# Own rows of the third gather loaded two chunks ahead, a mixed tile order and a two-step x2 in the cosine stage

## The chip, the cores and the metric

The kernel runs on one core of a Trainium2 chip. Its time is the device time of one execution in microseconds (us), and the number compared is the median over runs. TensorE (PE in the profile) does matmuls and transposes, VectorE (DVE) and ScalarE (ACT) work on whole tiles, GpSimd (POOL) issues the indirect transfers, which gather or scatter one row per partition by an index, and SyncE (SP) issues the direct transfers, in the order of its program.

## The reference

Four graph layers run on 100000 nodes with 64 features and 50000 edges (src, dst), the edges sorted by dst. After each layer comes x = layernorm(x + layer(x)).

```python
def sage_conv(x, edge_index, W_l, b_l, W_r):
    sums = jax.ops.segment_sum(x[src], dst, num_segments=n)
    mean = sums / jnp.maximum(cnt, 1.0)[:, None]
    return mean @ W_l.T + b_l + x @ W_r.T
# layer 0: two sage_conv with a leaky relu between, the result divided by its length
# layer 1: Wh = h @ W + b; per edge a cosine similarity sim of Wh[row] and Wh[col],
#          split in its positive and negative part, times an edge weight;
#          scale * (coeff[0] * prop_pos + coeff[1] * prop_neg + coeff[2] * Wh)
# layer 2: attention per edge with 4 heads, normalised over the edges of one row, summed per row
# layer 3: combined = concat([x, mean of x[src] over dst]); combined @ W + b
x = _layernorm(x + layer(x))
```

## The kernel before

An edge is a slot: the 50000 edges are padded to 128 partitions with 392 columns each, and a chunk is 28 columns (G), so a pass over all edges has 14 chunks (NCH). Nodes are held as 125 partitions with 800 rows each, in 50 tiles of 16 columns. The program is a list of stages, each with its own buffers and semaphores, and at the end of a stage all engines meet. In order of time: sort and plan, the first mean, a scatter of its rows, the second mean ("second_"), a second plan, the cosine layer ("cosine_"), the attention heads, the third rows, the last mean ("last_").

`mean_phase` serves three stages. For each chunk, VectorE runs a prefix chain over the 28 columns (one column at a time, in two halves, L1645), divides the sums (L1650), TensorE turns the rows and multiplies by the weights (L1535, L1545), and VectorE adds the bias (L1660). The row buffer has three slots (B = 3); TensorE raises `rows_used` when a chunk's rows have been turned. In "second_", which holds the program's third gather, GpSimd gathers the neighbours' rows from h1n (L1485), SP loads the slots' own rows from h1s (L1421), and x0 (L1424), which is added to the result further on; x0 has two buffers and `x0_used` counts their uses. For the chunk before, the same iteration of VectorE sums squares that ScalarE made (L1672, L1585), scales by the length, adds x0, takes statistics and writes scale and shift (L1694, L1695); ScalarE then normalises in 28 activations (L1597), and SP stores the output twice (L1435, L1437). Beside this, `NodeSecond` handles 19 node tiles ("second_ns_"). In "last_" both halves of the rows come by direct loads (L1418, L1421).

SP's loop in that stage, for t = 0 to 14, runs: the transfers of the node tiles of this share; the store of the output of chunk t-1, which waits for ScalarE; the store of the sums of chunk t, which waits for VectorE's chain; then the loads of chunk t+1. Chunks 0 and 1 are loaded ahead of the loop.

`cosine_phase` works on 14 chunks too: two gathers per chunk on GpSimd (L1906, L1910), turning and projecting on TensorE with 14 copies on ScalarE, and on VectorE the messages with a chain and statistics (L2016 to L2056), and the scale and shift of the chunk before (L2063 to L2068). ScalarE makes x2 of the chunk before from z, scale and shift in 28 activations (L1981). Beside this, `RowsThird` ("cosine_tl_") takes 28 tiles of slots (128 x 14 rows) and 50 tiles of nodes (125 x 16 rows), all slot tiles first. One step e of it works on four tiles at once: it loads tile e+1, turns and projects e, takes the statistics of e-1, roots and scales e-2 and e-3, writes tile e-3 on ScalarE (16 activations for nodes, L869; 28 for slots, L866 and L869) and stores e-4 (once for nodes, twice for slots). A buffer of the written tile is free again when the stores of the tile two before have landed. The 81 steps are shared out over the 14 chunks, half of a chunk's steps before the scales (`early`) and half after them (`late`).

Of the kernel before, what the change touches and what calls it, by code (L numbers as in the profile page):

```python
# [61 lines left out]
def need(engine, sem, value):  # L62

    if value > 0:
        engine.wait_ge(sem, value)
# [676 lines left out]
class RowsThird:  # L742
# [4 lines left out]

    def __init__(self, nc, m, ctx, slot_tiles, node_tiles):
        self.m = m
        self.tiles = [("slots", i) for i in slot_tiles] + [("nodes", i) for i in node_tiles]  # L750
        self.count = len(self.tiles)
        self.events = self.count + 3
        S, R = m.slots, self.R
        self.x1_slots, self.x2_slots, self.x3_slots = slots(m.x1t[0:S, :]), slots(m.x2t[S:2 * S, :]), slots(m.x3t[0:S, :])
        self.x1_nodes, self.x3_nodes = lanes(m.x1t[S:, :]), lanes(m.x3t[S:, :])
        sem, sb = ctx.sem, ctx.sb
        self.x_in = [sem(f"tl_x_in{i}") for i in range(3)]
        self.kept = [sem(f"tl_kept{i}") for i in range(2)]
        self.turned, self.copied, self.multiplied, self.added = (
            sem("tl_turned"), sem("tl_copied"), sem("tl_multiplied"), sem("tl_added"))  # L760
        self.var_ready, self.rooted, self.var2_ready, self.rooted2, self.scale_ready, self.x3_ready, self.step = (
            sem("tl_var_ready"), sem("tl_rooted"), sem("tl_var2_ready"), sem("tl_rooted2"), sem("tl_scale_ready"),
            sem("tl_x3_ready"), sem("tl_step"))
        self.xt = sb("tl_xt", [P, 3, K, D])
        self.y, self.x3t = sb("tl_y", [P, R, K, D]), sb("tl_x3t", [P, 2, K, D])
        self.x2t = sb("tl_x2t", [P, 2, 14, D]) if slot_tiles else None
        self.st = sb("tl_st", [P, K, nc.vector.BN_STATS_DIM])
        self.mdif = sb("tl_mdif", [P, K])
        self.msum, self.var, self.r1, self.r2, self.scale, self.shift, self.shift1 = (
            sb(f"tl_{n}", [P, R, K]) for n in ("msum", "var", "r1", "r2", "scale", "shift", "shift1"))  # L770
        self.tcp = sb("tl_tcp", [P, 2, 4 * P])
        self.ps_t = [ctx.bank(f"tl_ps_t{i}") for i in range(2)]
        self.ps_o = [ctx.bank(f"tl_ps_o{i}") for i in range(2)]
# [578 lines left out]
def mean_phase(nc, m, name, kind, source_tables, beside=None):  # L1352
# [10 lines left out]
    with Phase(nc, name) as ctx:  # L1363
# [49 lines left out]
        def _(sp):  # L1413
            def load(c):
                h = c % B
                if last:
                    need(sp, rows_used, c - B + 1)
                    sp.dma_start(rows[:, h, :, 0:D], slots(m.xsrc)[:, chunk(c), :]).then_inc(own_in[h], DMA)  # L1418
                if not first:
                    need(sp, rows_used, c - B + 1)  # L1420
                    sp.dma_start(rows[:, h, :, D:2 * D], own_dram[:, chunk(c), :]).then_inc(own_in[h], DMA)  # L1421
                if second:
                    need(sp, x0_used, c - 1)
                    sp.dma_start(x0[:, c % 2, :, :], x0_dram[:, chunk(c), :]).then_inc(x0_in[c % 2], DMA)  # L1424

            def keep_sums(c):
                sp.wait_ge(scan, G * (c + 1) + 1)
# [20 lines left out]
            if not first:  # L1448
                for c in range(AHEAD):
                    load(c)  # L1450
            for t in range(NCH + 1):
                if beside is not None and t < NCH:
                    for e in share(head.events, t, NCH):
                        head.sync(sp, e)
                if 0 <= t - 1 and not last:
                    keep(t - 1)
                if t < NCH:
                    keep_sums(t)
                if not first and t >= 1 and t - 1 + AHEAD < NCH:
                    load(t - 1 + AHEAD)  # L1460
            if first:
                sort.sync_store(sp)
            for h in range(2):
# [366 lines left out]
def cosine_phase(nc, m, node_tiles):  # L1830
# [6 lines left out]
    with Phase(nc, "cosine_") as ctx:  # L1837
# [118 lines left out]
        def _(act):  # L1956
# [16 lines left out]
                act.activation(scale[:, c % 2, 0:cols], var[:, 0:cols], ACT.Sqrt, bias=m.eps[:, 0:1], scale=1.0 / D  # L1973
                               ).then_inc(lane_rooted, 1)

            def normalise(c, to, z_tile, cols):
                act.wait_ge(scale_ready, c + 1)
                if c < NCH:
                    need(act, x2_kept[c % 2], DMA * (c // 2))
                for j in range(cols):  # L1980
                    ins = act.activation(to[:, j, :], z_tile[:, j, :], ACT.Identity,  # L1981
                                         bias=shift[:, c % 2, j:j + 1], scale=scale[:, c % 2, j:j + 1])
                ins.then_inc(x2_ready, 1)

            for c in range(NCH):
                for e in early(c):
                    tail.scalar(act, e)
                if c >= 1:
                    root(c - 1, G)
                for q in range(T):  # L1990
                    act.wait_ge(turned, T * c + q + 1)
                    need(act, projected, T * c + q - 1)
                    act.copy(turned_rows[:, (T * c + q) % 2, :], ps_t[(T * c + q) % 2][:, 0:QC * P]).then_inc(copied, 1)
                    if q:
                        copy_projection(c, q - 1)
                copy_projection(c, T - 1)
                for e in late(c):
                    tail.scalar(act, e)
                lengths(c)
                if c >= 1:  # L2000
                    normalise(c - 1, x2m[:, (c - 1) % 2, :, :], z[:, (c - 1) % 2, :, :], G)
            root(NCH - 1, G)
            normalise(NCH - 1, x2m[:, (NCH - 1) % 2, :, :], z[:, (NCH - 1) % 2, :, :], G)
            root(NCH, 1)
            normalise(NCH, fix_x2, fix_z, 1)

        @block.vector
        def _(vec):
# [48 lines left out]
                done.did(ins)  # L2057
                deviation(vec, done, st[:, 0:cols, :], msum[:, 0:cols], mdif[:, 0:cols], var[:, 0:cols]).then_inc(var_ready, 1)

            def scales(c, cols):  # L2060
                sc = scale[:, c % 2, 0:cols]
                vec.wait_ge(lane_rooted, c + 1)
                done.did(vec.reciprocal(sc, sc))  # L2063
                if c < NCH:
                    done.did(vec.tensor_tensor(sc, sc, m.b_last[:, chunk(c)], ALU.mult))
                else:
                    done.did(vec.tensor_tensor(sc, sc, m.b_ends[:, 0:1], ALU.mult))
                vec.scalar_tensor_tensor(out=shift[:, c % 2, 0:cols], in0=msum[:, 0:cols], scalar=-0.5, in1=sc,  # L2068
                                         op0=ALU.mult, op1=ALU.mult).then_inc(scale_ready, 1)

            vec.memset(prod[:, :, :], 0.0).then_inc(xs_zero, 1)
            vec.memset(bound[:, :], 0.0).then_inc(scan, 1)
            vec.wait_ge(padded, DMA)
            for c in range(NCH):
                for e in early(c):
                    tail.vector(vec, e)
                if c >= 1:
                    scales(c - 1, G)
                for e in late(c):
                    tail.vector(vec, e)  # L2080
                messages(c)
            scales(NCH - 1, G)
            vec.wait_ge(carried, 1)
            vec.wait_ge(fix_in, DMA)
            vec.tensor_tensor(fix_z[:, 0, :], fix_z[:, 0, :], ps_t[0][0:P, 0:D], ALU.add).then_inc(fixed, 1)
            vec.wait_ge(fixed, 1)
            statistics(NCH, fix_z, 1)
            scales(NCH, 1)
            vec.wait_ge(x2_ready, NCH + 1)
            vec.tensor_copy(fix_z[:, 0, :], fix_x2[:, 0, :]).then_inc(fixed, 1)  # L2090
            vec.wait_ge(fix_carried, 1)
# [413 lines left out]
```

## Time and profile before

| | us |
|---|---|
| median of 3 runs | 6680.09 |
| the runs | 6657.33 to 6685.42 |
| the profiled execution | 6659.93 |
| its span | 6657.8 |
| busy PE, DVE, ACT, POOL | 2398.0, 3572.6, 2923.4, 4063.8 |
| stage "second_" with the plan behind it | 1084 |
| stage "cosine_" | 1373 |
| stage "last_" | 653 |

The profile is of one execution. Busy times are sums over the whole span and say little of a single stage, since the stages have different limits. An idle time stands with the instruction that followed it, and with what released that instruction. A wait for several semaphores is put down to the one that came last.

### The profile page before, as it was taken

To read this page: it belongs to the slowest core of one execution; us is meant where nothing else is said; L and a number is where in the kernel's file an instruction comes from. 1 tells how busy PE (TensorE), PEld (TensorE's weight loads), DVE (VectorE), ACT (ScalarE), POOL (GpSimd) and SP (SyncE) were. 2 spreads that over 40 slices of the span, in tenths; PEclk is the share of its full clock that TensorE was granted. 3 is DMA by queue.
4 is the path that set the end of the run, shared out by engine and by line. 5 is a ranking of instruction groups with operands and counts; after the bars stand their busy time and mean duration, and the time that the engine had idled before them with its cause. 6 is when DMAs were issued, how large, how long until landed. Compare 5 with 4: busy or idle time off the path is not lost. (4 is left out here: it accounts for less than half of the span.)

```text
span 6657.8 us, 56485 instructions
## 1 busy us (share of the span) xinstructions
PE 2398.0 (36%) x13505; PEld 2084.1 (31%) x13505; DVE 3572.6 (54%) x11537; ACT 2923.4 (44%) x7164; POOL 4063.8 (61%) x3941
## 2 busy tenths in 40 slices
PE   2455554066343343213344434233300024443442
PEld 1344444044243333213234333133300013343332
DVE  4555555656434555535656777566565524544442
ACT  1434443167534344427776666332222225552332
POOL 5777775775573332057766660377567776663666
PEclk8777777577656566556666666566655556665555
DMA  2333343133333333324333332344322224434331
GB/s 82 100 107 103 113 122 104 51 112 106 102 87 96 95 87 88 86 62 128 119 114 116 107 111 92 78 101 92 93 92 98 74 83 129 135 126 92 83 82 38
DMA packets 579491, 646.87 MB, mean 97 GB/s; under 512 B 425816, under 2 KB 445916, under 8 KB 579155
## 3 DMA queue, kind: packets, MB, share of 16 engines
q1 hardware_dynamic: 453266, 523.72, 25.2%
q0 software_dynamic: 125888, 119.48, 8.4%
q8 instruction: 112, 1.84, 0.1%
q14 instruction: 225, 1.84, 0.1%
HBM read 314.94 MB, written 338.42 MB: 98 GB/s over the span
## 5 line engine op out<-in xcount | busy, mean ns | idle before, releaser
L1485 POOL DMA_INDIRECT second_rows<-h1n,gnn_a_src x392 | 380.8, 972 | 450.9 <-PEq L1562 318.2
L2312 POOL DMA_INDIRECT x3t<-third_rows_x3f,gnn_b_first_to x392 | 435.9, 1112 | 200.2 <-issue 123.3
L1906 POOL DMA_INDIRECT cosine_rows<-x1t,gnn_b_from x392 | 402.6, 1027 | 247.3 <-issue 121.1
L1496 POOL DMA_INDIRECT out<-last_out,gnn_a_to x392 | 397.2, 1013 | 247.6 <-issue 121.1
L1328 POOL DMA_INDIRECT h1n<-spread_rows,gnn_a_to x392 | 401.9, 1025 | 208.8 <-issue 120.2
L2322 POOL DMA_INDIRECT xsrc<-third_rows_x3e,gnn_b_pos x392 | 393.0, 1003 | 186.8 <-issue 123.9
L1490 POOL DMA_INDIRECT first_rows<-in_x,by_dst_a_dst x392 | 421.5, 1075 | 119.5 <-issue 119.5
L2149 POOL DMA_INDIRECT heads_rows<-x2t,gnn_b_next x392 | 407.7, 1040 | 134.0 <-issue 125.3
L1485 POOL DMA_INDIRECT first_rows<-in_x,gnn_a_src x392 | 411.4, 1049 | 119.3 <-issue 119.3
L1910 POOL DMA_INDIRECT cosine_rows<-x1a,gnn_b_dst x392 | 396.2, 1011 | 119.5 <-issue 119.5
L832 PE MATMUL cosine_tl_ps_o<-gnn_wy,cosine_tl_tcp 128*125 128x128 f32 (+1 forms) x1192 | 242.6, 385 | 627.2 <-DVE cosine_tl_y L904 618.1
L832 PEld LDWEIGHTS cosine_tl_ps_o<-gnn_wy,cosine_tl_tcp 128*125 128x125 f32 (+1 forms) x1192 | 224.9, 290 | 647.7 <-issue 449.4
L869 ACT ACTIVATE cosine_tl_x3t<-cosine_tl_y,cosine_tl_shift,cosine_tl_scale 125x64 f32<-125x64 f32 (+1 forms) x1192 | 402.9, 430 | 26.3 <-DMA x3t<-cosine_tl_x3t 26.0
L1535 PE MATMUL second_ps_t<-gnn_ident,second_rows 128*128 128x128 f32 x392 | 100.1, 406 | 626.4 <-DVE second_rows L1650 616.9
L1645 DVE SCALAR_TENSOR_TENSOR second_chain<-second_chain,gnn_a_same,second_rows 128x64 f32<-128x64 f32 x392 | 111.6, 285 | 333.0 <-DMA second_rows<-h1s 283.6
L215 ACT COPY first_srt_load<-first_srt_load 128x1024 f32<-128x1024 f32 x136 | 142.2, 1045 | 320.1 <-DVE first_srt_load L298 206.8
L1535 PEld LDWEIGHTS second_ps_t<-gnn_ident,second_rows 128*128 128x128 f32 x392 | 75.1, 229 | 636.0 <-DVE second_rows L1650 620.9
L990 ACT ACTIVATE third_rows_no_outt<-third_rows_no_u,third_rows_no_shift,third_rows_no_scale 125x64 f32<-125x64 f32 x800 | 270.3, 428 | 0.5 <-DVE third_rows_no_shift L1011 0.5
L1001 DVE TENSOR_TENSOR third_rows_no_u<-third_rows_no_ps_o,gnn_b 125x512 f32<-125x512 f32 x100 | 68.9, 691 | 322.2 <-PE third_rows_no_ps_o L968 321.1
L1645 DVE SCALAR_TENSOR_TENSOR first_chain<-first_chain,gnn_a_same,first_rows 128x64 f32<-128x64 f32 x392 | 111.7, 285 | 239.9 <-DMA first_rows<-in_x,by_dst_a_dst 226.8
L961 PE MATMUL third_rows_no_ps_t<-gnn_ident,third_rows_no_xt 125*128 125x125 f32 x400 | 91.8, 406 | 379.9 <-DMA third_rows_no_xt<-x3t 379.9
L2384 DVE SCALAR_TENSOR_TENSOR third_rows_x3f<-third_rows_x3f,gnn_b_same,third_rows_x3m 128x64 f32<-128x64 f32 x392 | 111.7, 285 | 203.6 <-DMA x3t<-third_rows_x3f,gnn_b_first_to 142.8
(525 smaller groups left out, 9906.0 us busy)
## 6 DMA issues: line engine op xcount, KB each, us to landing
first_nf_xt<-in_x SPq DMA_DIRECT2D x50, 500.0 KB
h1n<-first_nf_h1t SPq DMA_DIRECT2D x50, 500.0 KB
cosine_tl_xt<-x1t SPq DMA_DIRECT2D x50, 500.0 KB
x3t<-cosine_tl_x3t SPq DMA_DIRECT2D x50, 500.0 KB
third_rows_no_xt<-x3t SPq DMA_DIRECT2D x50, 500.0 KB
out<-third_rows_no_outt SPq DMA_DIRECT2D x50, 500.0 KB
spread_ns_xt<-in_x SPq DMA_DIRECT2D x31, 500.0 KB
x1t<-spread_ns_x1t SPq DMA_DIRECT2D x31, 500.0 KB
```

The lines of the kernel that those rows point to most:

```text
L832: ins = pe.matmul(self.ps_o[s][0:p, q * P:(q + 1) * P], self.tcp[:, s, q * p:(q + 1) * p], self.m.wy2[:, :], start=True, stop=True)
L869: ins = act.activation(self.x3t[0:p, h, j, :], self.y[0:p, r, j, :], ACT.Identity, bias=self.shift[0:p, r, j:j + 1], scale=self.scale[0:p, ...
L990: ins = act.activation(self.outt[:, h, j, :], self.u[:, h, j, :], ACT.Identity, bias=self.shift[:, h, j:j + 1], scale=self.scale[:, h, j:j ...
L1328: pool.indirect_dma_start(out=m.h1n, out_offset=at(m.a_to[:, k:k + 1]), in_=rows[:, c % 3, j, :], in_offset=None, bounds_check=N - 1, oob_ ...
L1485: pool.indirect_dma_start(out=rows[:, h, j, 0:D], out_offset=None, in_=source_tables[0], in_offset=at(m.a_src[:, c * G + j:c * G + j + 1]) ...
L1490: pool.indirect_dma_start(out=rows[:, h, j, D:2 * D], out_offset=None, in_=source_tables[1], in_offset=at(m.a_dst[:, c * G + j:c * G + j + ...
L1496: pool.indirect_dma_start(out=source_tables[0], out_offset=at(m.a_to[:, c * G + j:c * G + j + 1]), in_=out[:, c % 2, j, :], in_offset=None ...
L1906: pool.indirect_dma_start(out=rows[:, h, j, 0:D], out_offset=None, in_=m.x1t, in_offset=at(m.b_from[:, k:k + 1])).then_inc(rows_in[h], DMA)
L1910: pool.indirect_dma_start(out=rows[:, h, j, D:D + ROW2], out_offset=None, in_=m.x1a, in_offset=at(m.b_dst[:, k:k + 1])).then_inc(rows_in[h ...
L2149: pool.indirect_dma_start(out=rows[:, h, j, D:2 * D], out_offset=None, in_=m.x2t, in_offset=at(m.b_next[:, k:k + 1])).then_inc(rows_in[h], ...
L2312: pool.indirect_dma_start(out=m.x3t, out_offset=at(m.b_first_to[:, k:k + 1]), in_=x3f[:, c % 2, j, :], in_offset=None, bounds_check=S + m. ...
L2322: pool.indirect_dma_start(out=m.xsrc, out_offset=at(m.b_pos[:, k:k + 1]), in_=x3e[:, c % 2, j, :], in_offset=None, bounds_check=S - 1, oob ...
```

## The change

In `RowsThird` the two lists of tiles are merged by their relative place, so that slot and node tiles alternate evenly: the order begins N S N N S N S N N S (N a node tile, S a slot tile). In `mean_phase` the load of x0 becomes a function of its own; the load of the rows of chunk t+2 is issued at the head of iteration t, in "second_" and in "last_"; and in "second_" the store of the sums and the load of x0 come before the store of the output. In `cosine_phase` x2 is no longer made by ScalarE; VectorE makes it right after the shift with one multiplication and one addition over the whole chunk.

```diff
-        self.tiles = [("slots", i) for i in slot_tiles] + [("nodes", i) for i in node_tiles]
+        kinds = [("slots", list(slot_tiles)), ("nodes", list(node_tiles))]
+        self.tiles = [tile for _, tile in sorted(((n + 0.5) / len(which), (kind, i)) for kind, which in kinds
+                                                 for n, i in enumerate(which))]
...
-                if second:
-                    need(sp, x0_used, c - 1)
-                    sp.dma_start(x0[:, c % 2, :, :], x0_dram[:, chunk(c), :]).then_inc(x0_in[c % 2], DMA)
+
+            def load_x0(c):
+                need(sp, x0_used, c - 1)
+                sp.dma_start(x0[:, c % 2, :, :], x0_dram[:, chunk(c), :]).then_inc(x0_in[c % 2], DMA)
...
+            if second:
+                load_x0(0)
             for t in range(NCH + 1):
+                if not first and t + AHEAD < NCH:
+                    load(t + AHEAD)
                 if beside is not None and t < NCH:
                     for e in share(head.events, t, NCH):
                         head.sync(sp, e)
-                if 0 <= t - 1 and not last:
+                if first and 0 <= t - 1:
                     keep(t - 1)
                 if t < NCH:
                     keep_sums(t)
-                if not first and t >= 1 and t - 1 + AHEAD < NCH:
-                    load(t - 1 + AHEAD)
+                if second and t + 1 < NCH:
+                    load_x0(t + 1)
+                if second and 0 <= t - 1:
+                    keep(t - 1)
...
-            def normalise(c, to, z_tile, cols):
-                act.wait_ge(scale_ready, c + 1)
-                if c < NCH:
-                    need(act, x2_kept[c % 2], DMA * (c // 2))
-                for j in range(cols):
-                    ins = act.activation(to[:, j, :], z_tile[:, j, :], ACT.Identity,
-                                         bias=shift[:, c % 2, j:j + 1], scale=scale[:, c % 2, j:j + 1])
-                ins.then_inc(x2_ready, 1)
...
-            def scales(c, cols):
+            def normalise(c, to, z_tile, cols):
...
                 vec.scalar_tensor_tensor(out=shift[:, c % 2, 0:cols], in0=msum[:, 0:cols], scalar=-0.5, in1=sc,
                                          op0=ALU.mult, op1=ALU.mult).then_inc(scale_ready, 1)
+                if c < NCH:
+                    need(vec, x2_kept[c % 2], DMA * (c // 2))
+                vec.wait_ge(scale_ready, c + 1)
+                done.did(vec.tensor_tensor(to, z_tile, over_cols(sc, P, cols), ALU.mult))
+                vec.tensor_tensor(to, to, over_cols(shift[:, c % 2, 0:cols], P, cols), ALU.add).then_inc(x2_ready, 1)
```

The calls of ScalarE's `normalise` go, and those of VectorE's `scales` become calls of the new `normalise` at the same places.

## Rows read from the trace of the kernel before

**Rows 1.** Busy time by stage: third gather, cosine, last mean; columns as headed.

```profile
core 0: us, PE busy (x) PEld busy (x) DVE busy (x) ACT busy (x) POOL busy (x), PEclk, DMA share, GB/s
...
1786.00:2870.00 1084.00, 374.76 (x2019) 323.09 (x2019) 503.80 (x1643) 412.48 (x1026) 386.60 (x398) 0.59 0.34 92
2870.00:4243.00 1373.00, 505.26 (x2968) 474.44 (x2968) 858.78 (x3388) 922.29 (x2528) 800.72 (x786) 0.64 0.33 104
...
6005.00:6658.00 653.00, 225.68 (x1181) 217.50 (x1181) 247.35 (x964) 191.21 (x507) 400.16 (x395) 0.54 0.35 74
```

**Rows 2.** Waits in the third gather: us in total, times, longest us.

```profile
DVE second_chain L1645 <- DMA second_rows<-h1s: 283.6, 12, 24.8
...
DVE second_ns_rlen L724 <- ACT second_ns_rlen L679: 80.5, 12, 10.4
...
DVE second_chain L1645 <- DMA second_rows<-h1n,gnn_a_src: 36.3, 2, 30.5
```

**Rows 3.** VectorE in order of time, one period: start us, us, work, idle before.

```profile
2138.17 0.19 DVE L1695 SCALAR_TENSOR_TENSOR second_shift<-second_msum,second_scale 128x28 f32<-128x28 f32 x1
2138.28 2.21 DVE L1660 TENSOR_TENSOR second_raw<-second_ps_o,gnn_b 128x512 f32<-128x512 f32 x4
2163.73 4.46 DVE L1645 SCALAR_TENSOR_TENSOR second_chain<-second_chain,gnn_a_same,second_rows 128x64 f32<-128x64 f32 x14 [23.24 <-DMA second_rows<-h1s]
2168.10 2.01 DVE L1672 TENSOR_REDUCE second_ss<-second_out 128x28 f32<-128x1792 f32 x1
```

**Rows 4.** SP's queue in order of time, the same period.

```profile
2147.80 0.34 SPq L1435 DMA_DIRECT2D x1a<-second_out  x1
...
2148.66 5.57 SPq L1428 DMA_DIRECT2D sums<-second_chain  x1
2154.28 0.47 SPq L1421 DMA_DIRECT2D second_rows<-h1s  x1
```

**Rows 5.** ScalarE in order of time, the same period.

```profile
2138.39 9.38 ACT L1597 ACTIVATE second_out<-second_xs,second_shift,second_scale 128x64 f32<-128x64 f32 x28 [0.66 <-DVE second_shift L1695]
2147.68 1.68 ACT L1585 ACTIVATE second_out<-second_raw 128x1792 f32<-128x1792 f32 x1
```

**Rows 6.** Busy time and granted TensorE clock (PEclk) within that period.

```profile
2138.00:2163.70 25.70, 0.00 (x0) 0.00 (x0) 2.45 (x6) 10.96 (x29) 7.55 (x8) 0.50 0.70 174
...
2176.00:2206.00 30.00, 22.86 (x128) 20.60 (x128) 18.48 (x71) 14.56 (x35) 10.34 (x11) 0.73 0.06 12
```

**Rows 7.** Costliest groups of the page: busy us, mean ns, idle before, releaser.

```profile
L1485 POOL DMA_INDIRECT second_rows<-h1n,gnn_a_src x392 | 380.8, 972 | 450.9 <-PEq L1562 318.2
```

**Rows 8.** Groups by line, VectorE in the third gather.

```profile
L1679 DVE TENSOR_TENSOR second_xs<-second_raw,second_rlen 128x1792 f32<-128x1792 f32 x14 | 28.3, 2025 | 0.5
```

**Rows 9.** Groups by line, cosine stage.

```profile
L869 ACT ACTIVATE cosine_tl_x3t<-cosine_tl_y,cosine_tl_shift,cosine_tl_scale 125x64 f32<-125x64 f32 (+1 forms) x1192 | 402.9, 430 | 26.3 <-DMA x3t<-cosine_tl_x3t 26.0
...
L1981 ACT ACTIVATE cosine_x2m<-cosine_z,cosine_shift,cosine_scale 128x64 f32<-128x64 f32 x392 | 131.2, 425 | 0.8 <-DVE cosine_shift L2068 0.8
```

**Rows 10.** Waits in the cosine stage.

```profile
ACT cosine_tl_tcp L843 <- PE cosine_tl_ps_t L825: 62.8, 19, 42.1
```

**Rows 11.** VectorE's first wait behind the scales: a slot chunk, a node chunk.

```profile
3159.47 0.24 DVE L882 RECIPROCAL cosine_tl_r<-cosine_tl_r 128x14 f32<-128x14 f32 x1 [6.82 <-ACT cosine_tl_r L848]
...
3909.34 0.25 DVE L882 RECIPROCAL cosine_tl_r<-cosine_tl_r 125x16 f32<-125x16 f32 x1 [7.65 <-ACT cosine_tl_r L848]
```

**Rows 12.** ScalarE in order of time, cosine stage: node tiles, x2 at its end.

```profile
3881.20 5.41 ACT L869 ACTIVATE cosine_tl_x3t<-cosine_tl_y,cosine_tl_shift,cosine_tl_scale 125x64 f32<-125x64 f32 x16 [1.93 <-DMA x3t<-cosine_tl_x3t]
...
3961.66 0.31 ACT L848 ACTIVATE cosine_tl_r<-cosine_tl_r,gnn_eps 125x16 f32<-125x16 f32 x1 [10.83 <-DVE cosine_tl_r L895]
...
4221.11 9.39 ACT L1981 ACTIVATE cosine_x2m<-cosine_z,cosine_shift,cosine_scale 128x64 f32<-128x64 f32 x28 [0.84 <-DVE cosine_shift L2068]
```

**Rows 13.** SP's queue in order of time, cosine stage, after a chunk's messages.

```profile
3866.30 0.92 SPq L809 DMA_DIRECT2D x3t<-cosine_tl_x3t  x1
```

**Rows 14.** Waits in the last mean.

```profile
DVE last_chain L1645 <- DMA last_rows<-x3t: 9.3, 1, 9.3
```

More of the change, by code:

```diff
@@ L1999, in _ @@
                 lengths(c)
-                if c >= 1:
-                    normalise(c - 1, x2m[:, (c - 1) % 2, :, :], z[:, (c - 1) % 2, :, :], G)
             root(NCH - 1, G)
-            normalise(NCH - 1, x2m[:, (NCH - 1) % 2, :, :], z[:, (NCH - 1) % 2, :, :], G)
             root(NCH, 1)
-            normalise(NCH, fix_x2, fix_z, 1)
         @block.vector
@@ L2077, in _ @@
                 if c >= 1:
-                    scales(c - 1, G)
+                    normalise(c - 1, x2m[:, (c - 1) % 2, :, :], z[:, (c - 1) % 2, :, :], G)
                 for e in late(c):
@@ L2081, in _ @@
                 messages(c)
-            scales(NCH - 1, G)
+            normalise(NCH - 1, x2m[:, (NCH - 1) % 2, :, :], z[:, (NCH - 1) % 2, :, :], G)
             vec.wait_ge(carried, 1)
@@ L2087, in _ @@
             statistics(NCH, fix_z, 1)
-            scales(NCH, 1)
+            normalise(NCH, fix_x2[:, :, :], fix_z[:, :, :], 1)
             vec.wait_ge(x2_ready, NCH + 1)
```

## The prediction

> **What bounds the kernel now.** I read the stages first, then in each stage that the diff touches the list of waits, and then one period in order of time. The reader should see in [rows 1] that no engine is busy all through any of the three touched stages: in the third gather VectorE works 504 of 1084 us, in the cosine stage ScalarE works 922 of 1373 us, in the last stage GpSimd 400 of 653 us. So each is paced by a loop of waits, and the question is which wait ends last.
>
> In the third gather [rows 2] names it. VectorE's prefix chain stands 283.6 us in 12 waits for the own rows from h1s; the gathered rows cost it only 36.3 us, in the first two chunks. One period in time [rows 3 to 5] shows why. VectorE has written the shift at 2138.2, has added the bias by 2140.5 and then has nothing: the chain starts at 2163.73, after 23.24 us. Meanwhile ScalarE normalises (2138.39, 9.38 us), SP can then store the outputs (2147.80), pushes the sums store for 5.57 us, and only at 2154.28 issues the own rows, which land 9.4 us later, just when the chain starts. The load that VectorE needs is behind two stores that wait for ScalarE: issued one chunk ahead in the code, it is in fact issued in the period in which it is used.
>
> In the cosine stage ScalarE carries the x2 normalisation (131.2 us for 392 activations, [rows 9]), but in a hole: after it ScalarE waits 10.83 us for VectorE's next tile step [rows 12].
>
> **The change, part by part.**
>
> *Own rows two chunks ahead, third gather.* In iteration t SP now first issues the own rows of chunk t+2; their buffer is free once TensorE has turned chunk t-1. That load stands behind the store of chunk t-2's output, which waits for ScalarE's normalisation: about 10 us into VectorE's iteration t. The rows are read in iteration t+2, more than a whole period later, against a landing of 9.4 us. So the wait for h1s goes in all 12 chunks: 283.6 us.
>
> What is late next: between its two half chains VectorE sums squares that ScalarE makes. The bias ends at 2138.28 + 2.21 = 2140.5, a half chain (14 steps) takes 4.4 us, so VectorE stands ready at 2144.9. ScalarE's squares end at 2147.68 + 1.68 = 2149.4 [rows 5], behind the same 28 normalisations as before. New wait: 4.4 us per chunk, 12 x 4.4 = 53 us. The gain is 283.6 - 53 = 230 us. Everything from the sum of squares on stands in the same order as before, so I move it as a block.
>
> The second next is the gather: busy time and idle time less the 318.2 us for TensorE's release, (380.8 + 450.9 - 318.2) / 14 = 36.7 us per chunk [rows 7], against some 77 us per chunk now (1084 / 14) and 61 after. It has room. The x0 load is no longer tied to the own rows but keeps its condition (the chunk before the last has used its half) and is issued in mid iteration, a whole iteration before its use; it hid before and hides now. The stores of sums and outputs swap places: the sums store is needed two chunks later, the output store is only waited for by the square two chunks later. SP gets one new wait (TensorE's release of chunk t-1) in front of the node tiles' loads and the sums store; that release falls before the scan of chunk t that SP waited for anyway. If this cover were gone, the cost would be what is behind it on SP, at worst one landing of 9.4 us per chunk, 12 x 9.4 = 113 us.
>
> *Same edit, last gather.* The chain waited once, 9.3 us, for its own rows [rows 14]; these are the first chunk's, whose load does not move. I take 0; bounds -9 and +9 us (a third load now in flight beside the first).
>
> *x2 in two wide VectorE steps.* Removed from ScalarE: 28 activations, 9.4 us per chunk. Added to VectorE: a multiply and an add over 128x1792 with a broadcast operand. The trace has that form at 2.025 us [rows 8], so 4.1 us per chunk, 57 us in all. They stand after the scales, in the middle of a chunk's tile steps. There VectorE next finishes one tile step and then waits for ScalarE, which is busy with 14 copies: 7.65 us in a chunk of node tiles, 6.82 us in one of slot tiles [rows 11]. 4.1 us fits in both, so 0 of the 57 us. Without the cover it is 57 us. On ScalarE nothing is won, because the 9.4 us lay before a wait of 10.83 us for VectorE. Only after the last chunk is the normalisation on the path: there ScalarE's 9.39 us (at 4221.11, rows 12) gives way to 4.1 us, a gain of 5.3 us.
>
> *Even mix of slot and node tiles.* ScalarE sets the pace of a tile step; slot tiles cost it 28 activations, node tiles 16 (5.41 us, rows 12). Mixing moves none of that work. What it can change are the waits for transfers in chunks of node tiles alone, where ScalarE is quicker than the stores: 26.0 us for a landing of the x3 store [rows 9] and 62.8 - 42.1 = 20.7 us for tiles not yet turned [rows 10], 46.7 us together. In the new order four chunks still begin with two node tiles, five with node then slot, four with slot then node; the first kind keeps its wait of about 5 us, the second some 4, the third little, and slot tiles bring two stores in place of one. I take 0, bounds -47 (all such waits gone) and +45 us (the 13 chunks after the first each lose 3.5 us more).
>
> **Sum.** 230 + 5.3 = 235 us off the profiled execution's own 6659.93 us (span 6657.8 and 2.1 around it): 6425 us. That execution is the quick one: the median of the runs shown is 6680.09, 20 us above. I put half of that on top: 6435 us.
>
> **Rivals.**
>
> *A. The wait has a second leg.* A wait for several semaphores is put down to the last. The chain also waits for the gathered rows and for the sums store of two chunks earlier; were one of these just behind, half the gain would go. For it: all are waited for in one place. Against: GpSimd's gathers are held by buffers, not late [rows 7], and the sums in question were stored a period before. Also in this rival: SP reaches the early load late and the change does not do what it says. Half of 230 us: 6550 us. Chance 0.07.
>
> *B. TensorE comes out faster in the third gather.* The clock is at 0.50 (1.2 GHz) in the 25.7 us without matmuls and averages 0.73 in the 30 us burst behind [rows 6], so parts of the burst run at the lower level, and VectorE pays for it in waits for the tile lengths: 80.5 us in 12 waits, up to 10.4 us [rows 2]. If shorter pauses let the burst run at 2.4 GHz, these fall towards a third or a half: about 37 us more, 6398 us. Against: the bias, both half chains, the sum of squares and the new wait (2.2 + 4.4 + 4.4 + 2.0 + 4.4 = 17 us) stay without matmuls. The Trainium skill (TensorE: Matmul & The Clock Gate, What's actually happening) says that activity releases the throttle and that an idle engine falls back; by that rule pauses that stay would give this rival nothing. Chance 0.07.
>
> *C. The wide steps are on VectorE's path.* If VectorE and not ScalarE ends the tile steps, all 57 us count: 6492 us. For it: VectorE is busy 859 of 1373 us [rows 1] and the slack behind the added steps is only 2.7 to 3.6 us. Against: rows 11, in both kinds of chunk. Chance 0.08.
>
> *D. Slower than before: slot stores in the mix.* ScalarE may write tile k only when tile k-2's stores have landed. With node tiles between there are about 8 us for that (one keep of 5.41 us and the small steps about it). A node store issued at 3866.30 in the burst after a chunk landed only by 3881.20 [rows 12, 13], 14.9 us. If each of the 28 slot tiles' two stores did so, the wait would be 7 us each, 196 us. It decides at 8.4 us each (28 x 8.4 = 235, landing 16.4 us); at a landing of 18 us it is 280 us, and the kernel takes 6659.9 - 235 + 280 = 6705 us. Against: outside the burst node stores cost ScalarE next to nothing, and most of these pairs have a chunk's 12 us of copies or VectorE's messages between. Chance 0.02.
>
> **How the numbers follow.** The forecast has 0.76, A 0.07, B 0.07, C 0.08, D 0.02. The likeliest case alone, with the bounds of the mix and of the run's own 20 us, spans about 6390 to 6480. Taking in B and C the range is 6385 to 6500 us; A, D and stray cases are left out. About 0.5% (33 us) is what a measurement of this kernel can tell from no change: faster 0.95, within 0.03, slower 0.02.
>
> **What would show it.** In the changed profile the wait of the chain for h1s should be gone or a few us, ScalarE's square should appear before the sum of squares with some 4.4 us in 12 chunks, and the third gather's stage should shrink from 1084 to about 855 us. In the cosine stage no x2 activations, two VectorE steps near 2.03 us, VectorE's wait for ScalarE after them cut from about 7 to 3 us, and the stage within 40 us of 1373. The prediction is wrong if the chain waits for something else of 10 us or more per chunk, or if the cosine stage moves by more than 50 us.

## The result, and the profile after

| | us |
|---|---|
| changed kernel, median of 4 runs | 6377.82 (6370.82 to 6410.79) |
| kernel before, median of 4 runs beside it | 6677.52 |
| ratio | 0.9571, 95% interval 0.9543 to 0.9599 |
| profiled execution | 6370.82, span 6368.7 |

The forecast was 6435 us: 235 us off the profiled execution of before, and 10 us put on top of it. The ratio says 286 us (0.0429 x 6677.5); the two medians differ by 299.7 us. The sign held, and the sum was 51 us short by the ratio. The range of 6385 to 6500 us held only at its edge: the ratio applied to the median of 6680.09 us, from which the prediction started, gives 6393.5 us, but the changed kernel's own median lies 7 us below the range.

The three stages of [rows 1] in the changed kernel (same columns):

```profile
1790.50:2632.70 842.20, 352.75 (x2019) 303.97 (x2019) 505.34 (x1643) 412.29 (x1026) 401.81 (x398) 0.63 0.43 118
2632.70:3956.40 1323.70, 476.11 (x2968) 447.26 (x2968) 916.36 (x3418) 788.13 (x2135) 848.36 (x786) 0.65 0.34 108
5720.10:6368.70 648.60, 221.26 (x1181) 213.13 (x1181) 247.59 (x964) 191.25 (x507) 399.01 (x395) 0.54 0.32 74
```

The third gather went from 1084.0 to 842.2 us, the cosine stage from 1373.0 to 1323.7, the last mean from 653.0 to 648.6. In the cosine stage VectorE works 58 us more and ScalarE 134 less, as the two wide steps want it.

The waits of the third gather, against [rows 2]:

```profile
DVE second_ns_rlen L724 <- ACT second_ns_rlen L679: 74.7, 12, 6.9
...
DVE second_ss L1681 <- ACT second_out L1594: 58.0, 13, 8.9
DVE second_chain L1654 <- DMA second_rows<-h1n,gnn_a_src: 39.1, 2, 30.5
```

The wait of 283.6 us for h1s is no longer in the list, and a wait for ScalarE's square has come: 58.0 us in 13, of which 8.9 is the first chunk's, which was there before (8.9 in 1). One period on VectorE, SP and ScalarE shows the new order, against [rows 3 to 5]:

```profile
2074.98 0.25 DVE L1704 SCALAR_TENSOR_TENSOR second_shift<-second_msum,second_scale 128x28 f32<-128x28 f32 x1
2075.15 2.20 DVE L1669 TENSOR_TENSOR second_raw<-second_ps_o,gnn_b 128x512 f32<-128x512 f32 x4
2077.71 4.51 DVE L1654 SCALAR_TENSOR_TENSOR second_chain<-second_chain,gnn_a_same,second_rows 128x64 f32<-128x64 f32 x14 [0.35 <-DVE second_raw L1669]
2086.26 2.02 DVE L1681 TENSOR_REDUCE second_ss<-second_out 128x28 f32<-128x1792 f32 x1 [4.04 <-ACT second_out L1594]
```

```profile
2084.67 0.32 SPq L1438 DMA_DIRECT2D x1a<-second_out  x1
2085.03 0.43 SPq L1440 DMA_DIRECT2D x1t<-second_out  x1
2085.51 5.68 SPq L1423 DMA_DIRECT2D second_rows<-h1s  x1
```

```profile
2075.26 9.38 ACT L1606 ACTIVATE second_out<-second_xs,second_shift,second_scale 128x64 f32<-128x64 f32 x28 [0.73 <-DVE second_shift L1704]
2084.55 1.68 ACT L1594 ACTIVATE second_out<-second_raw 128x1792 f32<-128x1792 f32 x1
```

The chain starts 0.35 us after the bias instead of 23.24. SP still issues the rows' load some 10 us into the period, but now for the period after next: the chain at 2077.71 is that of chunk 5, the load at 2085.51 brings chunk 7. Between the half chains VectorE stands 4.04 us, since the square waits behind the 28 normalisations.

ScalarE's waits in the cosine stage, changed kernel:

```profile
ACT cosine_tl_r L850 <- DVE cosine_tl_r L897: 262.3, 14, 20.3
ACT cosine_tl_tcp L845 <- PE cosine_tl_ps_t L827: 57.7, 12, 45.2
ACT cosine_turned_rows L1993 <- PE cosine_ps_t L1936: 56.2, 9, 54.0
ACT cosine_proj L1977 <- PE cosine_ps_q L1943: 42.8, 97, 1.7
ACT cosine_tl_x2t L868 <- DMA x3t<-cosine_tl_x3t: 5.3, 4, 1.4
ACT cosine_tl_x3t L871 <- DMA x3t<-cosine_tl_x3t: 1.7, 4, 0.6
```

and before, two that [rows 9, 10] don't hold:

```profile
ACT cosine_turned_rows L1993 <- PE cosine_ps_t L1927: 63.4, 21, 58.0
ACT cosine_proj L1968 <- PE cosine_ps_q L1934: 54.9, 98, 1.7
```

ScalarE's hole after the messages grew from 10.8 to 20.2 us, by the normalisation that left it. The waits for the x3 store fell from 26.0 to 7.0 us, and those of the last two lines by 19 us. They are waits for TensorE's products, but the longest of the first kind, 58.0 us before and 54.0 after, is the stage's first, for the first gathered rows; without it the two fell by 15 us.

### The profile page after: what moved, and what is told of

Read it like the earlier page. It is cut to its first block and busy times, and to the rows that moved or that the text cites. A ratio compares the mean times of both kernels' runs of the same rounds, so it can differ in the third digit from the quotient of the medians.

```text
span 6368.7 us, 56122 instructions
## 1 busy us (share of the span) xinstructions
PE 2345.2 (37%) x13505; PEld 2036.2 (32%) x13505; DVE 3632.9 (57%) x11567; ACT 2789.8 (44%) x6771; POOL 4132.1 (65%) x3941
## 5 line engine op out<-in xcount | busy, mean ns | idle before, releaser
L1494 POOL DMA_INDIRECT second_rows<-h1n,gnn_a_src x392 | 396.0, 1010 | 249.3 <-issue 119.6
L1915 POOL DMA_INDIRECT cosine_rows<-x1t,gnn_b_from x392 | 417.6, 1065 | 153.9 <-issue 119.5
L1919 POOL DMA_INDIRECT cosine_rows<-x1a,gnn_b_dst x392 | 428.8, 1094 | 119.6 <-issue 119.6
L1554 PE MATMUL last_ps_o<-gnn_w,last_turned_rows 128*128 128x64 f32 x784 | 153.2, 368 | 173.6 <-ACT last_turned_rows L1626 173.6
L1554 PEld LDWEIGHTS last_ps_o<-gnn_w,last_turned_rows 128*128 128x128 f32 x784 | 151.6, 289 | 179.0 <-ACT last_turned_rows L1626 179.0
```

The lines of the kernel that those rows point to most:

```text
L1494: pool.indirect_dma_start(out=rows[:, h, j, 0:D], out_offset=None, in_=source_tables[0], in_offset=at(m.a_src[:, c * G + j:c * G + j + 1]) ...
L1554: ins = pe.matmul(ps_o[n % NO][0:P, col * D:(col + 1) * D], turned_rows[:, (T * c + q) % 2, r * P:(r + 1) * P], weight[:, :], start=True, ...
L1915: pool.indirect_dma_start(out=rows[:, h, j, 0:D], out_offset=None, in_=m.x1t, in_offset=at(m.b_from[:, k:k + 1])).then_inc(rows_in[h], DMA)
L1919: pool.indirect_dma_start(out=rows[:, h, j, D:D + ROW2], out_offset=None, in_=m.x1a, in_offset=at(m.b_dst[:, k:k + 1])).then_inc(rows_in[h ...
```

## The experiments

Ratios are to the kernel before, with 95% intervals. G is the profiled time from the first step of the third gather's chain to the cosine stage's first gather, C from there to the first gather of the heads.

| kernel | ratio | G | C |
|---|---|---|---|
| before | 1 | 1048.4 | 1372.9 |
| changed | 0.9571 (0.9543 to 0.9599) | 806.6 | 1323.6 |
| e1 early rows only | 0.9655 (0.9638 to 0.9672) | 827.6 | 1371.8 |
| e2 mix only | 0.9945 (0.9928 to 0.9963) | 1047.0 | 1333.8 |
| e3 wide x2 only | 0.9987 (0.9972 to 1.0002) | 1040.9 | 1363.9 |
| e4 order of SP only | 0.9621 (0.9604 to 0.9638) | 803.4 | 1371.9 |
| e6 changed, square first | 0.9505 (0.9481 to 0.9530) | 796.7 | 1326.7 |
| e7 before, three x3 buffers | 0.9989 (0.9970 to 1.0009) | 1068.6 | 1358.8 |
| e8 changed, tile written later | 0.9590 (0.9569 to 0.9611) | 820.8 | 1331.6 |
| e9 e6 and e8 | 0.9508 (0.9489 to 0.9527) | 762.5 | 1335.1 |
| e10 before, TensorE busier in cosine | 0.9983 (0.9970 to 0.9997) | 1052.0 | 1357.9 |
| e11 changed, TensorE busier in third gather | 0.9458 (0.9441 to 0.9476) | 743.8 | 1322.6 |
| e12 e6, e11 and e10's edit | 0.9417 (0.9396 to 0.9437) | 693.8 | 1336.3 |
| e13 e6 and e11 | 0.9397 (0.9380 to 0.9413) | 693.7 | 1321.5 |

Kernels with the same code in a stage show how far one profile can be trusted there. C is steady (before, e1, e4: 1371.8 to 1372.9; changed, e6, e11, e13: 1321.5 to 1326.7). G is not (before, e2, e3, e7, e10: 1040.9 to 1068.6; changed, e1, e8: 806.6 to 827.6; e6 and e9: 796.7 and 762.5); there the ratios decide.

**Each part alone.** e1 takes the change's loading and its order of SP's stores, e2 the merged list of tiles, e3 the two wide steps; their diffs are those parts of the change.

> Only the loading of the own rows two chunks ahead (third gather and last mean), with the stores of sums and output swapped; tile order and x2 as before. Theory: this edit gives the whole gain of the third gather, 283.6 us of waits for h1s less about 50 us of new waits for ScalarE's square, and a few us in the last mean; ratio about 0.963 (some 245 us less), cosine stage unchanged at about 1373 us. Rival: part of the third gather's gain needs the other edits (other traffic); then under 200 us less, ratio above 0.970.

> Only the mixed tile order; own rows and x2 as before. Theory M (the mix lets ScalarE's longer slot tiles lie beside VectorE's messages, so that the chunks of slot tiles alone, 104.8 us, fall to the 91 us of the others): about 40 us less in the cosine stage, ratio about 0.994. Theory X (x2 leaving ScalarE did it): 0 to 10 us less, ratio 0.999 to 1.000. Theory B (both are needed): 10 to 25 us less.

> Only x2 in two wide VectorE steps; own rows and tile order as before. Theory M: only the tail, about 5 us less, ratio 0.999. Theory X: 30 to 40 us less, ratio about 0.994 to 0.9955. Theory B: 10 to 25 us less. The prediction's rival C (the steps are on VectorE's path) would make it up to 50 us more.

e1 gives 0.0345 x 6676 = 230 us, e2 37 us (25 to 48), e3 9 us (-1 to 19): 276 us together, against 286 for all, which the intervals don't tell apart. In C, e2 and e3 give 39.1 and 9.0, together 48.1 against 49.3: the two edits of the cosine stage add, neither needs the other, and X and B fall. Which work the mix saved was still open. In e3, ScalarE and VectorE in the cosine stage:

```profile
ACT cosine_tl_r L848 <- DVE cosine_tl_r L895: 262.2, 14, 20.2
DVE cosine_tl_r L882 <- ACT cosine_tl_r L848: 103.0, 15, 67.5
```

The second wait was 157.3 us before: VectorE's 57 us lie in its own hole, ScalarE's lay in its.

**Is it the two chunks?** e4 leaves the load one chunk ahead and only moves the output's store behind it.

```diff
-                if 0 <= t - 1 and not last:
+                if first and 0 <= t - 1:
                     keep(t - 1)
                 if t < NCH:
                     keep_sums(t)
                 if not first and t >= 1 and t - 1 + AHEAD < NCH:
                     load(t - 1 + AHEAD)
+                if second and 0 <= t - 1:
+                    keep(t - 1)
```

> Third gather: the load stays one chunk ahead, at the same place in SP's loop behind the sums store, but the output's store is moved behind it; nothing else is changed. Theory (the load was late only because it stood behind a store that waits for ScalarE's normalisation): the wait for h1s goes as in the full change, ratio about 0.963. Rival (the rows need the longer lead of two chunks, for the buffer or for the landing): 100 us or more of the wait stay, ratio above 0.978.

```profile
DVE second_chain L1647 <- DMA second_rows<-h1s: 0.9, 1, 0.9
```

The wait for h1s fell to 0.9 us, the ratio is 0.9621: no worse than e1. The order in SP's queue was the cause; the second chunk of lead buys nothing.

**What the mix saved.** ScalarE's waits in e2:

```profile
ACT cosine_tl_r L850 <- DVE cosine_tl_r L897: 151.0, 14, 20.1
ACT cosine_tl_tcp L845 <- PE cosine_tl_ps_t L827: 59.6, 11, 45.4
ACT cosine_turned_rows L1995 <- PE cosine_ps_t L1929: 56.6, 9, 54.5
ACT cosine_proj L1970 <- PE cosine_ps_q L1936: 42.8, 97, 1.7
ACT cosine_tl_x2t L868 <- DMA x3t<-cosine_tl_x3t: 7.2, 6, 1.9
ACT cosine_tl_x3t L871 <- DMA x3t<-cosine_tl_x3t: 3.3, 5, 1.1
```

The first line is ScalarE's wait behind VectorE's messages. It was 151.0 us before as well, so theory M falls, though its size came out: nothing was won beside the messages. Against before, the other lines are 15.5 us less for landings of the x3 store, 18.9 less for TensorE's products (turned rows and projections) and 3.2 less for turned tiles: 37.6 of C's 39.1. The longest wait for turned rows and that for turned tiles are the stage's first, 58.0 and 42.1 us before, 54.5 and 45.4 in e2, and come to the same in sum. Without them the products give 15.4 us and the turned tiles 6.5.

What changed for the products is TensorE's clock. One chunk's projections, from the first to the last, before, in e2 and in e10 (columns as in [rows 1]):

```profile
3147.30:3157.80 10.50, 10.47 (x79) 10.45 (x79) 5.04 (x30) 6.52 (x13) 8.06 (x9) 0.84 0.55 160
```

```profile
3133.70:3142.50 8.80, 8.80 (x78) 8.78 (x79) 5.40 (x32) 6.40 (x12) 6.63 (x7) 1.00 0.39 115
```

```profile
3149.90:3158.70 8.80, 8.79 (x78) 8.77 (x79) 5.04 (x30) 6.39 (x12) 6.67 (x8) 1.00 0.57 182
```

At a granted clock of 1.00 throughout (2.4 GHz) they take 8.8 us. Before, that is so in 1 of the 14 chunks, in e2 in 8, in e10 in 13; the 14 spans add up to 150.9 us before and 135.4 in e2, 15.5 us less. Why TensorE comes to the projections at the higher level more often when the tiles are mixed is not shown.

e7 takes away the waits for the x3 store without a mix, e10 aims at those for the products.

```diff
-        self.y, self.x3t = ..., sb("tl_x3t", [P, 2, K, D])
+        self.y, self.x3t = ..., sb("tl_x3t", [P, 3, K, D])   # kept[k % 3], h = k % 3
...
-        fix_z, fix_x2 = sb("fix_z", [P, 1, D]), sb("fix_x2", [P, 1, D])
+        fix_z, fix_x2 = prod[:, 0:1, :], prod[:, 1:2, :]
```

The third buffer is not quite the only change: two small buffers, used once behind the last chunk, lie inside another one there.

> The kernel before, with a third buffer for the written tile x3 in the cosine stage (the slot tiles' x2 keeps two); nothing else is changed. It takes away ScalarE's wait for landings of the x3 store in chunks of node tiles (26.0 us in 18 waits) without mixing the tiles. Theory W (the mix won mostly because such waits for transfers went): 18 to 26 us less in the cosine stage, ratio 0.996 to 0.9975. Theory M (the mix won because ScalarE's longer slot tiles come to lie beside VectorE's messages): under 8 us less, ratio 0.999 or more.

```profile
ACT cosine_tl_tcp L843 <- PE cosine_tl_ps_t L825: 77.5, 27, 41.9
```

The 26.0 us are gone from e7's list, but the wait for turned tiles rose from 62.8 to 77.5 [rows 10]: 14.7 us, over half, came back there. C fell by 14.1 us; the ratio can't be told from 1. W, as put, falls short: it is little more than a third of the mix's 39 us.

```diff
                     turn(c, q)
+                    if q == 1:
+                        need(pe, proj_copied, T * c)
+                        for r in range(16):
+                            pe.matmul(ps_q[(T * c) % 2][0:P, 0:P], m.ident[:, :], m.ident[:, :], start=True, stop=True)
                     project(c, q - 1)
```

> The kernel before, and in each chunk of the cosine stage TensorE does 16 more multiplications of the identity between turning the second group of rows and the first projection, while it would stand idle; their result is not used. Theory T (in chunks of slot tiles alone TensorE pauses longer and comes out at its lower clock, and about half of the mix's gain is ScalarE waiting less for its projections): ScalarE's wait for the projections falls from 54.9 us to 43 us or less, the stage gets 12 to 20 us shorter, ratio 0.997 to 0.998. Rival (the clock has no part in it): the waits stay within 5 us of before, ratio 0.999 to 1.001, or above if the multiplications delay the projections.

ScalarE's waits, and the projections on TensorE (314 ns each before):

```profile
ACT cosine_turned_rows L1997 <- PE cosine_ps_t L1927: 58.7, 3, 58.1
ACT cosine_proj L1972 <- PE cosine_ps_q L1934: 46.0, 98, 5.4
```

```profile
L1934 PE MATMUL cosine_ps_q<-gnn_wg,cosine_turned_rows 128*128 128x128 f32 x784 | 104.6, 280 | 8.0 <-ACT cosine_turned_rows L1997 8.0
```

The projections' wait stops 3 us above the 43 that T named, but C fell by 15.0 us and the interval lies below 1. The gain is smaller than what the clock gives back (the 14 spans add up to 124.1 us), for the first projection now waits up to 5.4 us behind the multiplications. So 14 us can be had from buffers without a mix and 15 from TensorE's clock, each tried by itself; in e2 the list puts 22 us on transfers (15.5 and 6.5) and 15.4 on the clock.

**The waits that are left.** In e6, ScalarE's loop in the third gather makes the square first:

```diff
                     square(t - 1, raw[:, :, :], out[:, (t - 1) % 2, :, 0:D], KEPT * ((t - 1) // 2))
+                    if t >= 2:
+                        apply(t - 2, out[:, (t - 2) % 2, :, :], xs, G, KEPT * ((t - 2) // 2))   # the 28 normalisations
                     root_length(t - 1, G)
...
-                    normalise(t - 1, out[:, (t - 1) % 2, :, :], xs, G, KEPT * ((t - 1) // 2))
+                    normalise(t - 1, out[:, (t - 1) % 2, :, :], xs, G, KEPT * ((t - 1) // 2), apart=True)   # the root alone
```

> The changed kernel, and in the third gather ScalarE makes the square of a chunk before the 28 normalisations of the chunk before it, in place of after them. Theory (the wait left in the chain is VectorE's for the square behind the normalisations, 58.0 us in 13 waits): the wait falls to about 9 us (the first chunk's 8.9), the third gather's stage gets about 49 us shorter, ratio to the kernel before about 0.950. Rival (the wait only moves, to the tile lengths or to the outputs that come 4 us later): less than 15 us, ratio 0.955 or more.

The wait for the square is down to 1.8 us, and the ratio is 0.0066 (44 us) below that of the changed kernel, with intervals apart. In e6's profile, though, another wait is longer than the changed kernel's 74.7 us; in e9, below, which has the same third gather, it is not:

```profile
DVE second_ns_rlen L724 <- ACT second_ns_rlen L679: 106.0, 12, 10.4
```

```profile
DVE second_ns_rlen L724 <- ACT second_ns_rlen L679: 75.9, 12, 10.4
```

So the longer wait isn't the edit's doing; the part on TensorE's clock shows what differs between the two profiles.

In e8 the tile is written one step later, and ahead of the step's roots, so that ScalarE has one to write during the messages (its store also follows a step later):

```diff
+        if self.has(e - 4):
+            self.scalar_keep(act, e - 4)
...
-        if self.has(e - 3):
-            self.scalar_keep(act, e - 3)
```

> The changed kernel, and in the cosine stage ScalarE writes each tile one step later, ahead of the step's roots, so that it writes a tile while VectorE makes the messages (there it stands idle for 20.2 us). Theory (the first step after the messages is as long as ScalarE's writing, 5.4 us for a node and 9.5 us for a slot tile, where VectorE's part ends after some 4 us): 1.5 us less per chunk with a node and 6.6 us with a slot tile there, about 42 us in all, ratio about 0.951. Rival (the steps after it are paced by ScalarE's sum of work all the same): under 10 us, ratio 0.956 or more.

> The changed kernel with both of the last two edits: the square before the normalisations in the third gather and the tile written a step later in the cosine stage. If both theories hold, the gains add to about 90 us, ratio about 0.944; if one of the rivals holds, about 45 us, 0.950; if both, 0.956 or more.

C is 8 us longer in e8 and the ratio no lower; e9 stands where e6 does. The rival holds: nothing is won by it.

**TensorE's clock in the third gather.** Periods of the same work took 66.4 and 61.5 us within e1 (columns as in [rows 1]):

```profile
2042.00:2108.40 66.40, 36.79 (x172) 30.80 (x172) 40.37 (x134) 35.88 (x89) 37.27 (x36) 0.60 0.44 120
...
2222.60:2284.10 61.50, 30.47 (x172) 25.43 (x172) 40.32 (x134) 35.75 (x89) 26.84 (x28) 0.67 0.45 125
```

VectorE and ScalarE work as long in both; TensorE works 6.3 us less for the same matmuls, and its granted clock is 0.60 in one and 0.67 in the other. GpSimd issued 8 more gathers in the first, but no chunk after the second waits for gathered rows. TensorE comes to each burst out of a pause. The first matmul of a burst, before and in the changed kernel, with the idle time ahead of it:

```profile
2176.59 1.12 PE L1535 MATMUL second_ps_t<-gnn_ident,second_rows 128*128 128x128 f32 x4 [43.11 <-DVE second_rows L1650]
```

```profile
2094.76 1.12 PE L1544 MATMUL second_ps_t<-gnn_ident,second_rows 128*128 128x128 f32 x4 [24.75 <-DVE second_rows L1659]
```

The change has shortened the pause from 43 to 25 us; the 25.7 us of [rows 6] were only a part of it. e11 makes TensorE work ahead of the burst:

```diff
+                if second:
+                    need(pe, copied, T * c + 1 - NT)
+                    pe.wait_ge(scan, G * c + G // 2 + 2)
+                    for r in range(16):
+                        pe.matmul(ps_t[(T * c) % NT][0:P, 0:P], m.ident[:, :], m.ident[:, :], start=True, stop=True)
                 pe.wait_ge(mean_ready, c + 1)
                 turn(c, 0)
```

> The changed kernel, and in the third gather TensorE does 16 more multiplications of the identity in each chunk, started when the second half of the prefix chain has begun, up to some 6 us before the rows are there to be turned; their result is not used. Theory T (the stage's remaining waits for TensorE's products stand on the clock with which it starts the burst, as the periods of 66 and 61.5 us for the same work suggest): the waits for the tile lengths fall from 74.7 us to about 50, the periods go below 61.5 us, ratio 0.951 to 0.954. Rival (the burst is paced by ScalarE's copies and VectorE, or falls to the lower level all the same): within 5 us of the changed kernel, ratio 0.956 to 0.958.

The pause and the burst in the changed kernel, then the pause, the additional work (each multiplication leaves two records) and the burst in e11:

```profile
2070.40:2095.20 24.80, 0.44 (x2) 0.44 (x3) 15.46 (x41) 15.33 (x44) 14.73 (x16) 0.55 0.50 127
2095.20:2125.00 29.80, 21.28 (x128) 19.02 (x126) 19.49 (x71) 16.53 (x41) 11.69 (x13) 0.73 0.40 123
```

```profile
2062.80:2080.60 17.80, 0.20 (x2) 0.01 (x1) 9.29 (x25) 15.00 (x43) 13.37 (x15) 0.62 0.29 91
2080.60:2086.20 5.60, 5.52 (x32) 5.36 (x32) 5.13 (x14) 0.00 (x0) 4.24 (x5) 0.68 1.01 229
2086.70:2105.00 18.30, 16.37 (x128) 14.27 (x128) 16.39 (x63) 10.53 (x21) 14.40 (x13) 1.00 0.72 212
```

```profile
DVE second_ss L1686 <- ACT second_out L1599: 58.1, 13, 8.9
...
DVE second_ns_rlen L724 <- ACT second_ns_rlen L679: 16.1, 11, 1.9
```

The 128 matmuls of the burst now run at 1.00 (2.4 GHz) throughout and need 18.3 us, where 29.8 went by in the changed kernel at a mean of 0.73, and the wait for the tile lengths falls from 74.7 to 16.1 us, far below the 50 expected. The ratio is 0.0113 (75 us) below the changed kernel's.

The head of the burst, the matmuls on the gathered rows, shows the level in one chunk each of the changed kernel, e6 and e11:

```profile
2094.80:2110.60 15.80, 15.12 (x86) 14.72 (x87) 11.16 (x39) 4.10 (x7) 0.95 (x1) 0.61 0.67 213
```

```profile
2082.50:2101.00 18.50, 17.82 (x86) 17.42 (x87) 11.16 (x40) 4.10 (x7) 7.51 (x6) 0.50 0.96 254
```

```profile
2086.80:2097.20 10.40, 9.72 (x86) 9.49 (x87) 10.16 (x39) 4.10 (x7) 8.46 (x7) 1.00 0.97 279
```

The changed kernel's profile has 15.8 us in eleven of the 14 chunks, e6's 18.5 us (1.2 GHz all through) in nine, e9's, with the code of e6, anything from 13.5 to 18.5 us, and e11's and e13's 10.4 us in all 14. That is why G scatters between profiles of the same code, and why e6's profile hides part of what its ratio shows. Why one execution settles at one pattern and another elsewhere is not shown; the length of the pause alone doesn't decide it, since the chunk of e6 above came out of 20.4 us of pause and that of the changed kernel out of 24.75.

> The changed kernel with the square before the normalisations in the third gather, and with TensorE's additional multiplications in both stages. If T holds in both stages the gains add to those of the square first (ratio 0.9505): 0.944 to 0.948. If not, 0.950 to 0.953.

> The changed kernel with the square before the normalisations and with TensorE's additional multiplications in the third gather alone, not in the cosine stage. If the additional multiplications cost time in the cosine stage once the tiles are mixed (1336.3 us against 1322.6 to 1326.7 us without them), this comes out 10 to 13 us below the version with both, at about 0.940; if that difference is only how the stage falls out from run to run, within 4 us of it, 0.9413 to 0.9423.

With both edits in the third gather G falls from 743.8 to 693.8 us, by 50, and comes out alike in e12 and e13. By the ratios of e11 and e13 the square first is worth 41 us with the clock up (44 without), so the two gains add. The additional multiplications in the cosine stage, worth 15 us before the mix, cost 15 us of C behind it (1336.3 against 1321.5). ScalarE's wait for the projections, e12 and e13, shows the cost:

```profile
ACT cosine_proj L1995 <- PE cosine_ps_q L1957: 57.2, 98, 5.3
```

```profile
ACT cosine_proj L1991 <- PE cosine_ps_q L1957: 42.6, 98, 1.7
```

In e13 the projections run at 1.00 throughout in 8 of 14 chunks without them, so there is less to win, and the wait behind the multiplications, up to 5.3 us, stays. By the ratios e12 and e13 can't be told apart, since their intervals overlap. e13, median 6261.04 us, is faster than both kernels.

## Why the prediction was right or wrong

- **Own rows, third gather: right, with its size.** The wait of 283.6 us is gone, and the stage is at 842 us where about 855 were forecast. The new wait was put at 4.4 us in 12 chunks, 53 us; it is 4.04 in the period shown and 58.0 - 8.9 = 49.1 in all. e1 alone gives the 230 us of the forecast. It was the order that mattered, as the working said, and e4 shows that the lead of two chunks in the change's name did not.
- **Last gather: right.** Its wait of 9.3 us [rows 14] is still there, at 9.4; the stage's 4 us are no more than the same code differs by between profiles (636.3 to 640.7 us from the first chain step on in e3 and e7).
- **Wide x2: right.** The steps took 2.03 us each, lie in VectorE's hole, and ScalarE's hole grew by what it lost. Forecast 5.3 us, C says 9.0; by the ratio, -1 to 19 us, it can't be told from nothing.
- **The mix: wrong in size, and the reason for most of the shortfall.** The step that failed is "I take 0, bounds -47 ... and +45"; it is -37. It failed twice. The 46.7 us of transfer waits were taken to stay with the node tiles that still come in pairs; of these, the waits for the x3 store fell from 26.0 to 10.5 us in e2 and those for turned tiles from 20.7 to 14.2. And the sum asked only for transfers: the 15 us by which ScalarE waited less for TensorE's products, whose clock rose, had no term, though the list of waits had them at 54.9 and 63.4 us. That the mix stays within its bounds is luck: the -47 was made for transfers alone, of which 22 us went. The whole stage moved by 49.3 us: past the 40 that were to hold if all was right, and just short of the 50 that were to show the prediction wrong.
- **The level.** The 10 us put on top were for the median; the executions of the changed kernel lie about as far above its profiled one (7 us at the median).

The 51 us, then: mix 37, x2 4, and some 10 us by which the full change beat its parts, which lie within the intervals of the ratios and have no cause shown.

The rivals: A fell, no second leg showed (the chain waits for gathered rows in the first two chunks alone, as before). C fell with e3. D fell: the slot tiles wait 5.3 us for their stores in the whole stage, where 196 were feared. B had the right mechanism and the wrong trigger. Shorter pauses alone did little: the pause ahead of a burst fell from 43.1 to 24.8 us, the waits for the tile lengths only from 80.5 to 74.7. The argument against B, that a pause without matmuls stays, was sound, though it is 25 us and not the 17 of the working. The Trainium skill (TensorE: Matmul & The Clock Gate, What's actually happening) says that activity releases the throttle, and e11 agrees: with work in the pause the burst ran at 1.00.

## What to carry to other kernels

A load that is written one chunk ahead is only ahead if nothing in front of it on its queue waits for the present chunk: read the issue time, not the loop index, and move the waiting store behind the load before deepening the lead. Where tiles of two kinds follow each other in blocks, ask of each block which waits it has alone, TensorE's products among them, and cost a mix by those waits and not only by the work that it leaves in place. Where an engine with two clock levels starts each burst out of a pause, the waits for it can be worth more than the next stall in the list: here 75 us for 16 multiplications per chunk, against 44 for the square. Where more than half of the bursts already run at the higher level, the same multiplications can delay more than they give (15 us lost in e12).

## What the runs showed of the hardware

- The level of TensorE's clock in a burst differed between executions and within one, for the same instructions: periods of 66.4 and 61.5 us in e1 (granted clock 0.60 and 0.67), 85.0 and 77.9 us in the kernel before (0.58 and 0.65). With 16 multiplications in the pause ahead of it, the head of the burst ran at 1.00 in all 14 chunks (e11, e13).
- Of transfers of 0.9 MB issued back to back on SP, the third occupied its queue for 5.5 to 5.9 us whichever it was: the sums store in [rows 4], the rows' load in the changed kernel, while the two ahead of it took 0.3 to 0.4 us.
- Waits for a store's landing, 26.0 us, were taken away by a buffer, and 14.7 us of them came back as waits for turned tiles, whose loads TensorE then waited for 75.6 us instead of 69.8 (e7).
